# Sums of q: one multiplication a pair, kept in PSUM, copied into each tile's score bank

### What is the reference?

```python
-jnp.sum(jnp.abs(q[b, s, h, :] - k[b, t, h, :]), axis=-1) / sqrt(64)
```

### What was edited?

The eight products of the sum with the selector are done once a pair, into two PSUM banks called `kept`: for the first pair ahead of the loop, and for each later one at the start of the last tile of the pair before it. In each tile VectorE copies `kept` (128x750 f32, PSUM to PSUM) into the score bank of the tile that comes next, after its row 8 (in a last tile at its end, row 6, for the first tile of the next pair). TensorE waits for that copy at the start of a tile, and the row products add onto it.

```diff
@@ -620,6 +620,7 @@
         zero = ext[1][0:8, :, :, :, :].rearrange("p k h t r -> p (k h t r)")
         sc = [psum(ctx, f"sc{k}", [128, 2, 512]) for k in range(2)]
         acc = [psum(ctx, f"acc{k}", [128, 512]) for k in range(2)]
+        kept = psum(ctx, "kept", [128, 2, 512])
 
         vset = semaphore(ctx, "vset")
         turn_c = semaphore(ctx, "turn_c")
@@ -628,6 +629,8 @@
         made_vec = semaphore(ctx, "made_vec")
         made_act = semaphore(ctx, "made_act")
         ring_free = semaphore(ctx, "ring_free")
+        sums_made = semaphore(ctx, "sums_made")
+        bank_set = semaphore(ctx, "bank_set")
         ex_made = semaphore(ctx, "ex_made")
         z_made = semaphore(ctx, "z_made")
         rz_made = semaphore(ctx, "rz_made")
@@ -640,7 +643,7 @@
         NLOADS = 2 + 4 + 4 * HALF_NH + 2 * HALF_NH
         NA = made_before(HALF, True)
         NV = HALF - NA
-        EXP_AT, Z_AT, RZ_AT, A_AT, EXT_AT, KEEP_AT = 6, 9, 10, 12, 14, 15
+        EXP_AT, FILL_AT, Z_AT, RZ_AT, A_AT, EXT_AT, KEEP_AT = 6, 8, 9, 10, 12, 14, 15
         BACK_AT, FORWARD_AT = 2, 5
 
         def rows(t):
@@ -695,6 +698,8 @@
                                          .rearrange("(t p) d -> p t d", p=32)).then_inc(pair_in[g], 16)
                             sp.dma_start(vf[g][32 * j:32 * j + LBLK, NBLK - 1, :],
                                          scratch_v[bass.ds(b * L + 32 * (NBLK - 1), LBLK), cols]).then_inc(pair_in[g], 16)
+                sp.wait_ge(group_done, NPAIR * NG + 1)
+                sp.sem_inc(pair_in[0], 16 * NLOADS)
 
             @block.tensor
             def _(pe):
@@ -726,17 +731,23 @@
                     if part == parts - 1:
                         mm.then_inc(group_done, 1)
 
+                def sums(g, b):
+
+                    pe.wait_ge(pair_in[g], b * (16 * NLOADS) + 16 * NLOADS)
+                    for h in range(2):
+                        for j in range(HALF_NH):
+                            mm = pe.matmul(kept[32 * j:32 * j + 32, h, 0:HALF], select[:, 32 * j:32 * j + 32],
+                                           ksum[g][:, h * HALF:(h + 1) * HALF], start=True, stop=True)
+                    mm.then_inc(sums_made, 1)
+
                 def tile(n, g, t, b):
 
                     T = n * NT + t
                     bank = sc[t % 2]
-                    pe.wait_ge(ex_made, T + 1)
-                    if t == 0:
-                        pe.wait_ge(pair_in[g], b * (16 * NLOADS) + 16 * NLOADS)
-                    for h in range(2):
-                        for j in range(HALF_NH):
-                            pe.matmul(bank[32 * j:32 * j + 32, h, 0:HALF], select[:, 32 * j:32 * j + 32],
-                                      ksum[g][:, h * HALF:(h + 1) * HALF], start=True, stop=False, skip_group_check=True)
+                    pe.wait_ge(bank_set, T + 1)
+                    if t == NT - 1:
+                        pe.wait_ge(bank_set, (n + 1) * NT)
+                        sums(1 - g, b + g)
                     for i in range(rows(t)):
                         k = ROWS * t + i
                         if on_scalar(k):
@@ -768,6 +779,7 @@
                 for h in range(2):
                     mm = pe.matmul(sc[1][:, h, 0:HALF], zero[:, 0:128], zero[:, 0:HALF], start=True, stop=True)
                 mm.then_inc(ring_free, RING)
+                sums(0, 0)
                 with pe.Fori(0, B) as b:
                     for g in range(2):
                         for t in range(NT):
@@ -811,6 +823,12 @@
             @block.vector
             def _(vec):
 
+                def fill(n, par, pair, tiles):
+
+                    vec.wait_ge(sums_made, n + pair)
+                    vec.wait_ge(ex_made, n * NT + tiles)
+                    vec.tensor_copy(sc[par][:, :, 0:HALF], kept[:, :, 0:HALF]).then_inc(bank_set, 1)
+
                 def add_one(T, par):
 
                     vec.wait_ge(ex_made, T + 3)
@@ -869,6 +887,8 @@
                                 vec.wait_ge(ring_free, n * HALF + (k + 1))
                                 vec.tensor_scalar(flat(ring[:, (HALF * g + k) % RING, :, :]), flat(qx[g][:, :, :]),
                                                   xs[g][:, 0, k:k + 1], xs[g][:, 1, k:k + 1], ALU.max, ALU.add).then_inc(made_vec, 1)
+                            if at(FILL_AT, i, t):
+                                fill(n, (t + 1) % 2, 2 if t == NT - 1 else 1, t + 2)
                             if at(Z_AT, i, t):
                                 add_one(T, par)
                             if at(RZ_AT, i, t):
@@ -883,6 +903,7 @@
                             if t == GROUP and at(KEEP_AT, i, t):
                                 keep(n, 1 - g, b + g)
 
+                fill(0, 0, 1, 1)
                 with vec.Fori(0, B) as b:
                     pair(b, 0)
                     pair(b, 1)
```

### What does the profiler show before the change?

One profiled execution on the slowest core, in us unless ns is written; L12 is line 12 of the kernel. 1 busy time (PEld: TensorE's weight loads), 2 busy tenths in 40 slices (PEclk: granted clock), 3 DMA queues, 4 the chain that ended last, 5 costly groups with the idle time before them and its releaser, 6 DMA issues. The chain is left out here.

```text
span 8949.1 us, 255296 instructions
## 1 busy us (share of the span) xinstructions
PE 8741.1 (98%) x115382; PEld 7003.0 (78%) x115382; DVE 6953.8 (78%) x5259; ACT 7728.7 (86%) x3721; POOL 54.9 (1%) x32
## 2 busy tenths in 40 slices
PE   7599999999999999999999999999999999999989
PEld 3279997989948987889968898688857888598863
DVE  3388888888888888888888888888888887888863
ACT  2299999999999999999989999999999999999965
POOL 1000000000000000000000000000000000000000
PEclk9799999999999999999999999999999999999989
DMA  2310000101010010100000010100001010000000
GB/s 79 123 17 2 17 2 2 17 2 17 2 17 2 2 17 2 17 2 17 2 10 8 2 17 2 17 2 17 2 2 17 2 17 2 17 2 2 2 12 8
DMA packets 134892, 114.72 MB, mean 13 GB/s; under 512 B 110954, under 2 KB 114474, under 8 KB 133530
## 3 DMA queue, kind: packets, MB, share of 16 engines
q1 hardware_dynamic: 133792, 98.00, 5.3%
HBM read 57.74 MB, written 40.22 MB: 11 GB/s over the span
## 5 line engine op out<-in xcount | busy, mean ns | idle before, releaser
L749 PE MATMUL sc<-ring,window 128*32 128x375 f32 x96000 | 7966.4, 478 | 1.7 <-DVE ring L870 1.7
L800 ACT ACTIVATE ring<-qx,xs 128x3000 f32<-128x3000 f32 x2624 | 7178.1, 2792 | 727.1 <-PE sc L749 726.2
L870 DVE TENSOR_SCALAR ring<-qx,xs 128x3000 f32<-128x3000 f32 x3376 | 6131.3, 1837 | 1478.9 <-PE sc L749 1405.0
L749 PEld LDWEIGHTS sc<-ring,window 128*32 128x32 f32 x96000 | 6124.6, 109 | 1306.6 <-issue 389.8
L722 PEld LDWEIGHTS acc<-ext,vf 128*32 128x32 f32 x9408 | 362.5, 109 | 38.2 <-issue 9.9
L709 PE MATMUL acc<-ex,vb 128*32 128x375 f32 x3088 | 382.9, 478 | 1.5 <-DVE ex L827 1.5
L722 PE MATMUL acc<-ext,vf 128*32 128x128 f32 (+1 forms) x9408 | 374.6, 270 | 0.2 <-DVE ext L835 0.2
L835 DVE STREAM_TRANSPOSE ext<-ex 128x768 f32<-128x768 f32 x385 | 374.1, 972 | 0.6
L785 ACT ACTIVATE ex<-sc 128x750 f32<-128x750 f32 x385 | 299.1, 777 | 5.6 <-PE sc L749 5.6
L738 PE MATMUL sc<-ksum,select 128*32 128x375 bf16 x3072 | 261.0, 324 | 33.8 <-DMA vf<-scratch_v 17.6
L738 PEld LDWEIGHTS sc<-ksum,select 128*32 128x32 bf16 x3072 | 187.1, 95 | 91.4 <-issue 33.8
(11 more groups left out here) (179 smaller groups left out, 1021.8 us busy)
## 6 DMA issues: line engine op xcount, KB each, us to landing
scratch_v<-vs SPq DMA_DIRECT2D x24, 1000.0 KB
qx<-scratch_qk SPq DMA_DIRECT2D x64, 375.0 KB
scratch_qk<-qs SPq DMA_DIRECT2D x32, 375.0 KB, 14.2
vb<-scratch_v SPq DMA_DIRECT2D x128, 92.0 KB
vf<-scratch_v SPq DMA_DIRECT2D x64, 184.0 KB
xs<-scratch_x SPq DMA_DIRECT2D x16, 187.5 KB
vb<-scratch_v SPq DMA_DIRECT2D x128, 1.8 KB
scratch_x<-xt SPq DMA_DIRECT2D x1, 1500.0 KB, 5.0
```

The source lines that it names most:

```text
L749: mm = pe.matmul(bank[32 * j:32 * j + 32, h, 0:HALF], window[:, HALF_NH * g + j, ROWS - 1 - i:3 * ROWS - 1 - i], ring[:, slot, j, h * HALF ...
L800: act.activation(flat(ring[:, (HALF * g + k) % RING, :, :]), flat(qx[g][:, :, :]), ACT.Abs, bias=xs[g][:, 1, k:k + 1], scale=0.5).then_inc ...
L870: vec.tensor_scalar(flat(ring[:, (HALF * g + k) % RING, :, :]), flat(qx[g][:, :, :]), xs[g][:, 0, k:k + 1], xs[g][:, 1, k:k + 1], ALU.max, ...
```

### How long did it take before?

| what | value |
|---|---|
| median of three runs | 8943.42 us (8937.65 to 8949.63) |
| profiled execution, its own time | 8950.86 us |
| its span in the profile | 8949.1 us |
| TensorE matmul busy | 8741.1 us (98%) |
| TensorE weight loads busy | 7003.0 us (78%) |
| VectorE busy | 6953.8 us (78%) |
| ScalarE busy | 7728.7 us (86%) |
| mean granted TensorE clock | 0.988 of full speed |

### What did the forecast say?

TensorE was taken to set the attention's pace, with VectorE's copies fitting its idle time. 121 us saved on sums, less 8 us at pair ends, leaves 113 us: 8943 becomes about 8830 us, range 8800 to 8858.

### What happened to the run time?

The kernel now needs 1.2% less time.

The changed kernel takes 8837.42 us (median of four runs, 8834.62 to 8847.18); the kernel before took 8946.52 us beside it (four runs). The ratio is 0.988, with a 95% interval of 0.9868 to 0.9891: 109 us less. The forecast was 8830 us, in a range of 8800 to 8858.

The account below looks back on a forecast made before the run.

Parts of the forecast that it names:

- VectorE's copies are free within its idle time: On VectorE: 385 added copies, 350 to 385 us in all, fit its 1479 us idle and cost no time.
- The rival by which a copy in PSUM holds up TensorE's own writes: At each VectorE copy TensorE stands still: 365 us back against 121 saved, about 9187 us; slower by over 0.2%: 0.05.
- The price of a set of sums: At each tile's start on TensorE: eight sums cost 0.33 us, what 21.20 us leaves after 264 passes at 79 ns.
- What is given back: At pair ends, the copy delays the next pair's first rows: 0.5 us for each of 16 pairs, 8 us.
- The main term: In the attention on TensorE: 367 fewer sets of sums at 0.33 us, 121 us less.

### Why was the forecast right, and where its terms were off?

**The main cause.** TensorE sets the pace of the attention, and the eight bf16 products with which it used to open each tile (a set of sums) cost it 0.32 us; the change takes away 367 of 384 such sets. One turn of the loop (48 tiles) became 14.4 us shorter for 46 sets gone, 1027.25 to 1012.87 us; with every set made twice it became 15.3 us longer, 1042.50 us, and the kernel took 9081 us instead of 8945. Inside the pairs the time of a tile fell from 21.85 to 21.53 us (median), and to the same 21.53 us with the sums left out and no copy in their place. 367 x 0.32 us is 117 us, against 109 us measured between the medians and 111 us in the attention of the two profiles.

**That VectorE's copies are free within its idle time: right, and shown.** The copies are 385 of 0.94 us, as estimated (0.9 to 1.0), 362 us in all. With the copies added to the kernel before, its sums left in place, the time was 8949.5 us against 8944.8 (ratio 1.0005, 0.9995 to 1.0014), and the attention of the profiled execution 8231.05 us against 8231.25. With a second copy behind each in the changed kernel the time was 8841.4 us against 8837.4. The rival by which a copy in PSUM holds up TensorE's own writes, up to 9187 us, is out: the row passes kept 79.0 ns with a copy in their midst. A copy must be waited for only if it comes late; in all tiles but the first of a pair it was done 11.8 to 14.4 us before TensorE began the tile, and ahead of a pair's first tile 4.0 to 6.9 us before (1.8 us at the very start).

**The price of a set of sums: a little too high.** The forecast's 0.33 us was the remainder of 21.20 us after 264 passes at 79 ns. It carries the error of the pace 264 times. Turns, which divide by 46 or 48, give 0.31 to 0.32 us, and the direct distance from the start of the sums to that of the first row is 0.32 us. That took about 4 us off the forecast's 121 us.

**What is given back: right in size, wrong in kind.** The forecast allowed 8 us, 0.5 us at the end of each of 16 pairs, where the copy stands between the exponential and the next pair's first rows. The traces show about as much, but little of it there.
- In the middle of a turn that place cost about 0.16 us: the stretch from one pair to the next fell from 10.69 to 10.53 us in the mean, where the 0.32 us of the sums had gone. Eight of these make 1.3 us. The place is tight nonetheless: a second copy behind the first cost 0.81 us there.
- At the edge of the loop, the end of every second pair, the copy cost nothing that can be seen. TensorE stood idle for 2.1 to 2.5 us there before, with no releaser shown, and for 2.0 to 2.5 us after. VectorE's rows do start later, but the first of them was done before TensorE went on, as VectorE's timeline shows:

```profile
4464.49 0.98 DVE L853 STREAM_TRANSPOSE ext<-ex 128x768 f32<-128x768 f32 x1
4467.65 3.60 DVE L888 TENSOR_SCALAR ring<-qx,xs 128x3000 f32<-128x3000 f32 x2 [2.19 <-issue]
```

  A row block takes 1.84 us, so this one was done at about 4469.5 us, and TensorE's row began at 4470.32 us; at the seven edges the row was done 0.50 to 0.96 us before. The wait is put down to VectorE's row only because that came last among what the profile shows; what it really is stays open.
- About 5 us went to something that the forecast had not: slow edges. Four of the seven edges instead of one had their first three rows at a lower granted clock, which cost up to 1.68 us each. That three more of them were due to the change is not shown. Their number went from 1 to 7 of 7 over the seven kernels that ran, and sums put back at the edge alone left 6 of 7; what decides it stays open.
- The attention's first rows began later, since VectorE now copies first: 3.68 us after the first product instead of 2.53 us, 1.15 us more. The first tile's passes against the values came 9.40 us after it instead of 7.74 us. That is 1.7 us, and the 0.5 us beyond the later row goes with the granted clock, which stood at the lower level for longer; this part is not shown to be the change's, for with the copies added beside the sums the passes came after 9.05 us, though the first row began after 2.53 us as before.

Together: 117 less 1.3, 5 and 1.7 is 109 us; the attention of the two profiles differs by 110.8 us, and the 109 us between the medians also hold what the other stages differ by. The main term and the free copies were forecast as they turned out. That the whole came within 4 us, 113 forecast and 109 measured, is partly luck: a set of sums was sized 3% too high, and the give-back named the wrong place for about the right amount.

### What carries over to other kernels?

When one engine has no idle time and another waits for it all along, a set-up step moved from the first to the second is worth its pace on the first, start to start, and not its busy time: these products counted 261 us busy and were worth about 122 us. Work for the waiting engine is free where its result is wanted much later. It comes through where that engine stands between two stages, as soon as the slack there is used up; look for such places (here the ends of pairs, where the first copy cost 0.16 us and a second 0.81 us) before counting idle time as one sum. To size a step of a third of a microsecond, double it: turns of the loop with twice the sums gave the price to a few per cent, where the whole kernel's time, with 12 us between its runs, gave it only roughly.

### What did the runs show of the hardware?

- After an idle stretch of 2.0 to 2.7 us at the loop's edge TensorE's granted clock stood at the lower of its two levels (1.2 instead of 2.4 GHz) for about three rows at some edges and not at others: 23 of 49 edges in seven profiled executions. An edge is the start of a turn of the loop. At a slow edge the granted clock read from 0.50 to 0.70 over the first 3 us, and the first 48 row passes took 4.9 to 5.7 us instead of 4.0 us (with two copies, 5.5 and 5.9 instead of 4.5 us). Idle stretches of like length led to either: 2.00 us to a slow edge and 2.32 us to a fast one in the same execution. For small changes, turns with the same kind of edge are to be compared. The Trainium skill ("TensorE: Matmul & The Clock Gate", section "Part 1: The HAM clock gate") calls these levels the idle and the busy state, and warns that the same kernel shows a different number of slow passes at its start from run to run. The traces agree with the two levels, 0.50 and 1.00 of full speed; the second no run here shows, since each kernel was profiled once.
- A copy of 128x750 f32 from PSUM to PSUM took 0.94 us on VectorE, from one pair of banks to another and in place alike (939 and 941 ns), and TensorE's passes into another bank ran at 79.0 ns all the while.
- The stage ahead of the attention differs between profiled executions by more than some changes are worth: the attention's first product began between 404.88 and 416.82 us. The attention itself took 8231.25 and 8231.05 us in two kernels that differ by copies which nothing waits for, so a small change is better read from that stage alone than from the whole time.
- Eight bf16 products of 128x375 on 32 columns took 0.32 us from their start to that of the row behind them, and sixteen 0.65 us, 0.04 us each; an f32 pass of the same shape took 0.079 us.
